# Token shift of a recurrent layer folded into split weights, in three of its matrix products

### Which function is being tuned?

```python
# b, l, e = 16 sequences, 128 positions, 256 features; DM = 32, h = 32 heads of s_ = 8
xa = _ln(x, ln1_w, ln1_b)
sx = jnp.concatenate([state[:, 1:2] - xa[:, :1], xa[:, :-1] - xa[:, 1:]], axis=1)
xxx = jnp.tanh((xa + sx * maa_x) @ maa_w1).reshape(b, l, 5, DM)
xxx = jnp.einsum('blfd,fde->blfe', xxx, maa_w2)
xm = xa[:, :, None] + sx[:, :, None] * (maa_stack + xxx)
...
x1 = x + og * g @ Wo.T
xc = _ln(x1, ln2_w, ln2_b)
sx2 = jnp.concatenate([state[:, 0:1] - xc[:, :1], xc[:, :-1] - xc[:, 1:]], axis=1)
xk2 = xc + sx2 * ffn_maa_k
xr2 = xc + sx2 * ffn_maa_r
rr = jax.nn.sigmoid(xr2 @ Wfr.T)
kk = jnp.square(jax.nn.relu(xk2 @ Wfk.T))
return x1 + rr * (kk @ Wfv.T)
```

### What does the change do?

The mixing network's input `xa + sx * maa_x` is never formed. With m the mixing vector, a weight W is split once into `own` = W - mW and `before` = mW; the product is then `own` against the columns 1 to 128 of `xa` plus `before` against the columns 0 to 127, accumulated in the same bank. The same holds for Wfk and Wfr. Each of the three products has twice the matmuls. GpSimd's `sx2` and VectorE's `mixin`, `xk` and `xr` go away; `sx` stays, as the mixes read it. The split is made by nine VectorE instructions between attention and the feed-forward block, and TensorE waits for it there.

```diff
         def difference(e):
             need(pool, s["z"], e.n * NM - NM)
-            need(pool, s["mixin"], e.n - 1)
             shift(e.n, xa[e.slot], sx[e.slot], "xa", "edge", "sx")
...
             if e:
                 difference(e)
-            if t:
-                need(pool, s["xk"], t.n)
-                shift(t.n, xa2, sx2, "xc", "edgec", "sx2")
             key_value(3)
...
+        def shifts(name):
+            own, before = shifted[name]
+            return [(wt, eb, l0) for eb in range(EB) for wt, l0 in ((own, 1), (before, 0))]
+
         def mixing(e):
-            pe.wait_ge(s["mixin"], e.n + 1)
-            for eb in range(EB):
-                nc.tensor.matmul(feat(e)[:, 0:N], maa1[:, eb, 0:128], mixin[:, eb, :], start=(eb == 0), stop=(eb == EB - 1))
-            for eb in range(EB):
-                last = nc.tensor.matmul(feat(e)[0:DM, N:2 * N], maa1[:, eb, 128:160], mixin[:, eb, :], start=(eb == 0), stop=(eb == EB - 1))
+            pe.wait_ge(s["xa"], e.n + 1)
+            pe.wait_ge(s["edge"], e.n + 1)
+            for c0, c1, rows, n0 in ((0, 128, 128, 0), (128, 160, DM, N)):
+                for k, (wt, eb, l0) in enumerate(shifts("maa")):
+                    last = nc.tensor.matmul(feat(e)[0:rows, n0:n0 + N], wt[:, eb, c0:c1], xa[e.slot][:, eb, :, l0:l0 + L1],
+                                            start=(k == 0), stop=(k == 2 * EB - 1))
             last.then_inc(s["maa"], 1)
...
             if t:
-                pe.wait_ge(s["xk"], t.n + 1)
+                pe.wait_ge(s["xc"], t.n + 1)
+                pe.wait_ge(s["edgec"], t.n + 1)
                 for ob in range(EB):
-                    for eb in range(EB):
-                        last = nc.tensor.matmul(pair(T7)[:, ob, :], w["Wfk"][:, eb, ob * 128:(ob + 1) * 128], xk[:, eb, :],
-                                                start=(eb == 0), stop=(eb == EB - 1))
+                    for k, (wt, eb, l0) in enumerate(shifts("Wfk")):
+                        last = nc.tensor.matmul(pair(T7)[:, ob, :], wt[:, eb, ob * 128:(ob + 1) * 128], xa2[:, eb, :, l0:l0 + L1],
+                                                start=(k == 0), stop=(k == 2 * EB - 1))
                 last.then_inc(s["kkp"], 1)
-                to_positions(xr, w["Wfr"], T6, "rrp")
+                for b in range(GB):
+                    for k, (wt, eb, l0) in enumerate(shifts("Wfr")):
+                        last = nc.tensor.matmul(T6[:, b * E1:(b + 1) * E1], xa2[:, eb, b, l0:l0 + L1], wt[:, eb, :],
+                                                start=(k == 0), stop=(k == 2 * EB - 1))
+                last.then_inc(s["rrp"], 1)
...
             scan(2)
-            if e:
-                mixing_input(e)
-            if t:
-                need(dve, s["rrp"], t.n)
-                dve.wait_ge(s["xc"], t.n + 1)
-                dve.wait_ge(s["sx2"], t.n + 1)
-                for dst, name in ((xk, "ffn_maa_k"), (xr, "ffn_maa_r")):
-                    for eb in range(EB):
-                        last = nc.vector.scalar_tensor_tensor(bl(dst[:, eb, :]), bl(sx2[:, eb, :]), v(name, eb), xa2[:, eb, :, 1:L1 + 1], ALU.mult, ALU.add)
-                last.then_inc(s["xk"], 1)
             scan(3)
...
             pe.wait_ge(weights_in, 16 * len(loads))
+            pe.wait_ge(shift_set, len(SHIFTS))
             first_group, rest = phases[2]["tensor"](pe)
...
+            for k, (name, mix, wt, _) in enumerate(SHIFTS):
+                own, before = env["g_shifted"][name]
+                i = VECS.index(mix)
+                for eb in range(EB):
+                    last = nc.vector.tensor_scalar(before[:, eb, :], wt[:, eb, :], env["g_vec"][:, eb, i:i + 1], None, ALU.mult)
+                last.then_inc(shift_scaled, 1)
+                dve.wait_ge(shift_scaled, k + 1)
+                nc.vector.tensor_tensor(own[:, :, :], wt[:, :, :], before[:, :, :], ALU.subtract).then_inc(shift_set, 1)
```

More of the change, by code:

```diff
@@ L662, in early_tiles @@
     xa = [keep(f"g_xa_{i}", [128, EB, GB, L1 + 1], F32) for i in range(2)]
-    mixin = keep("g_mixin", [128, EB, N], F32)
     th5, th5b = keep("g_th5", [128, N], F32), keep("g_th5b", [DM, N], F32)
     norms = [(keep(f"g_stats{i}", [128, GB, 6], F32), keep(f"g_mv{i}", [128, GB, 2], F32), keep(f"g_rstd{i}", [128, GB], F32)) for i in range(2)]
-    return x_in, st1, xn, sx, xa, mixin, th5, th5b, norms
+    return x_in, st1, xn, sx, xa, th5, th5b, norms
 def recurrent(nc, env):
@@ L697, in cols @@
         return tile[:, :, :].rearrange("p a n -> p (a n)")
-    x_in, st1, xn, sx, xa, mixin, th5, th5b, norms = env["early_tiles"]
+    x_in, st1, xn, sx, xa, th5, th5b, norms = env["early_tiles"]
+    shifted = env["g_shifted"]
     NZ = 4
@@ L722, in recurrent @@
     x1 = sb("g_x1", [128, GB, E1], F32)
-    xn2, xa2, sx2 = sb("g_xn2", [128, GB, E1], F32), sb("g_xa2", [128, EB, GB, L1 + 1], F32), t3("g_sx2t")
-    xk, xr, kk = t3("g_xk"), t3("g_xr"), t3("g_kk")
+    xn2, xa2 = sb("g_xn2", [128, GB, E1], F32), sb("g_xa2", [128, EB, GB, L1 + 1], F32)
+    kk = t3("g_kk")
     th2, y = sb("g_th2", [128, GB, E1], F32), sb("g_y", [128, GB, E1], F32)
@@ L747, in recurrent @@
     g_vin = [sem(f"g_vin{i}") for i in range(NU)]
-    names = ("stats aggr var rstd normed feat xa edge sx mixin maa th5 xxx z xm proj evac projg gth gsd ewd kv edge2 scan rs summed ruk cb "
+    names = ("stats aggr var rstd normed feat xa edge sx maa th5 xxx z xm proj evac projg gth gsd ewd kv edge2 scan rs summed ruk cb "
              "cv og cent sq var2 sd vg rgt rgtc rb on on2 gated wo x1 "
-             "stats2 aggr2 var3 rstd2 normed2 feat2 xc edgec sx2 xk kkp kkr kk rrp th2 fvp y fin").split()
+             "stats2 aggr2 var3 rstd2 normed2 feat2 xc edgec kkp kkr kk rrp th2 fvp y fin").split()
     s = {n: sem("g_" + n) for n in names}
@@ L1047, in affine @@
             need(act, s["sx"], e.n - 1)
-            need(act, s["mixin"], e.n - 1)
+            need(act, s["maa"], e.n - 1)
             need(act, s["xm"], e.n * NM - NM)
@@ L1115, in run @@
             if t:
-                need(act, s["xk"], t.n)
+                need(act, s["rrp"], t.n)
                 act.wait_ge(s["feat2"], t.n + 1)
@@ L1163, in edge @@
                 need(dve, s["sx"], e.n - 1)
+                need(dve, s["maa"], e.n - 1)
                 nc.vector.tensor_copy(xa[e.slot][:, :, :, 0], st1[e.slot][:, :, :]).then_inc(s["edge"], 1)
@@ L1170, in first_norm @@
             normalise(e.n, 0, x_in[e.slot], xn, "rstd", "normed")
[L1172 to L1176, removed]
-            for eb in range(EB):
-                last = nc.vector.scalar_tensor_tensor(bl(mixin[:, eb, :]), bl(sx[e.slot][:, eb, :]), v("maa_x", eb), xa[e.slot][:, eb, :, 1:L1 + 1], ALU.mult, ALU.add)
-            last.then_inc(s["mixin"], 1)
         def run(x, e, f, m, t):
@@ L1186, in mix @@
                     kind, eb = MIX_ORDER[i // EB], i % EB
+                    if i == 0:
+                        dve.wait_ge(s["sx"], f.n + 1)
                     need(dve, s["xm"], f.n * NM + i - NZ + 1)
@@ L1250, in edge @@
                 def edge():
-                    need(dve, s["sx2"], t.n)
+                    need(dve, s["rrp"], t.n)
                     nc.vector.tensor_copy(xa2[:, :, :, 0], st0[t.slot][:, :, :]).then_inc(s["edgec"], 1)
@@ L1281, in run @@
                 nc.vector.scalar_tensor_tensor(cols(out_t[t.slot]), cols(y), 0.5, cols(x1), ALU.mult, ALU.add).then_inc(s["fin"], 1)
-        return {NPAIR - 1: [lambda: first_statistics(first)], NPAIR: [lambda: first_norm(first)],
-                NPAIR + 1: [lambda: mixing_input(first)]}, lambda: iterations(dve, run)
+        return {NPAIR - 1: [lambda: first_statistics(first)], NPAIR: [lambda: first_norm(first)]}, lambda: iterations(dve, run)
     return {"tensor": tensor, "scalar": scalar, "vector": vector, "gpsimd": gpsimd, "sync": sync}
@@ L1319, in program @@
         env["g_hvec"] = sb("g_hvec", [128, EB, 2], F32)
+        SHIFTS = (("maa", "maa_x", env["g_maa1"], NMIX * DM), ("Wfk", "ffn_maa_k", env["g_w"]["Wfk"], E1), ("Wfr", "ffn_maa_r", env["g_w"]["Wfr"], E1))
+        env["g_shifted"] = {name: (sb("g_own_" + name, [128, EB, n], F32), sb("g_before_" + name, [128, EB, n], F32)) for name, _, _, n in SHIFTS}
         loads = [(env[name], W[name]) for name in shapes] + [(env["g_w"][name], W["g_" + name]) for name in MATS]
@@ L1322, in program @@
         ident_cast = sem("ident_cast")
+        shift_scaled, shift_set = sem("shift_scaled"), sem("shift_set")
         env.update(consts_in=consts_in, const_set=const_set, nconst=16 * 6)
```

### What did one profiled run look like?

One profiled execution on the slowest core, in us unless ns is written; L12 is line 12 of the kernel. 1 busy time (PEld: TensorE's weight loads), 2 busy tenths in 40 slices (PEclk: granted clock), 3 DMA queues, 4 the chain that ended last, 5 costly groups with the idle time before them and its releaser, 6 DMA issues. The chain is left out here.

```text
span 815.7 us, 11894 instructions
## 1 busy us (share of the span) xinstructions
PE 642.4 (79%) x3792; PEld 380.2 (47%) x3792; DVE 595.1 (73%) x1154; ACT 330.6 (41%) x607; POOL 295.8 (36%) x295
## 2 busy tenths in 40 slices
PE   0579999999999996878867778978787887865554
PEld 0335554555555432343544546554464555553333
DVE  6288888888888752755386887788798888877822
ACT  4116777777777783223311313322231332312122
POOL 2332233223321102331363574645457464534301
PEclk9989999999999996889877788787887978787576
DMA  6545555655564436361153232040412304040000
GB/s 208 133 128 130 151 153 161 156 153 150 159 155 132 116 103 184 115 169 51 40 130 86 58 86 71 14 117 26 117 40 62 81 14 114 17 116 27 0 14 13
DMA packets 84978, 80.56 MB, mean 99 GB/s; under 512 B 10688, under 2 KB 74560, under 8 KB 84928
## 3 DMA queue, kind: packets, MB, share of 16 engines
q1 hardware_dynamic: 79424, 73.38, 34.0%
q10 hardware_dynamic: 5504, 6.56, 2.7%
HBM read 48.19 MB, written 31.46 MB: 98 GB/s over the span
## 5 line engine op out<-in xcount | busy, mean ns | idle before, releaser
L294 DVE TENSOR_REDUCE mx<-bank 128x2 f32<-128x512 f32 x256 | 167.4, 685 | 39.0 <-PE bank L152 34.5
L234 ACT ACTIVATE prob<-bank 128x512 f32<-128x512 f32 x256 | 148.3, 599 | 66.0 <-PE bank L162 63.4
L152 PE MATMUL bank<-KS,QS 112*128 112x256 bf16 x512 | 103.6, 287 | 9.7 <-DVE mx L294 6.7
L1204 DVE TENSOR_TENSOR_SCAN g_S<-g_wS,g_a 128x256 f32<-128x256 f32 x128 | 106.0, 889 | 1.1
L162 PE MATMUL bank<-QS,KS 114*128 114x256 bf16 x512 | 97.9, 274 | 4.2 <-ACT prob L234 2.3
L853 POOL TENSOR_TENSOR g_xm<-g_z,g_xa 128x256 f32<-128x256 f32 x80 | 60.5, 781 | 88.3 <-DVE g_z L1190 88.3
L176 PE MATMUL bank<-prob,VA 128*32 128x256 f32 x1024 | 81.8, 391 | 0.4 <-ACT prob L234 0.4
L867 POOL TENSOR_TENSOR g_a<-g_vbc,g_k 128x1016 f32<-128x1016 f32 x32 | 79.3, 2480 | 2.3 <-DMA g_vbc<-v_scratch 2.3
L152 PEld LDWEIGHTS bank<-KS,QS 112*128 112x128 bf16 x512 | 38.2, 100 | 71.9 <-DVE mx L294 35.0
L344 POOL TENSOR_TENSOR parts<-rest,zero 128x512 bf16<-128x512 f32 x16 | 16.6, 1040 | 123.2 <-DVE rest L315 123.2
L948 PE MATMUL bank<-g_a,g_headsum 128*32 128x256 f32 x256 | 24.4, 458 | 44.8 <-DVE g_a L1207 44.8
(11 more groups left out here) (148 smaller groups left out, 1188.9 us busy)
## 6 DMA issues: line engine op xcount, KB each, us to landing
g_vbc<-v_scratch SPq DMA_DIRECT2D x32, 512.0 KB, 7.2
raw_scratch<-raw SPq DMA_DIRECT2D x16, 512.0 KB, 2.7
stack_scratch<-parts SPq DMA_DIRECT2D x32, 192.0 KB, 2.2
QS<-stack_scratch SPq DMA_DIRECT2D x32, 192.0 KB, 3.5
KS<-stack_scratch SPq DMA_DIRECT2D x32, 192.0 KB, 4.5
xin<-in_x_ctx ACTq DMA_DIRECT2D x16, 256.0 KB, 2.8
stack_scratch<-parts SPq DMA_DIRECT2D x32, 128.0 KB, 2.1
q_scratch<-qkvT SPq DMA_DIRECT2D x16, 128.0 KB, 2.4
```

The source lines that it names most:

```text
L152: last = nc.tensor.matmul(SM[hh][:, a * T:(a + 1) * T], QS[b.slot][0:SROWS, hh, 2 * tp + a, qb * 128:(qb + 1) * 128], KS[b.slot][0:SROWS, ...
L234: nc.scalar.activation(prob[u % NPROB][:, :, :].rearrange("p a t -> p (a t)"), SC[u % 2][:, :], ACT.Exp, scale=1.0 / math.sqrt(D0)).then_i ...
L294: nc.vector.tensor_reduce(mx[:, qb, NTILE * hh + 2 * tp:NTILE * hh + 2 * tp + 2], SM[hh][:, :].rearrange("p (a t) -> p a t", a=2), AX_X, A ...
L1204: last = nc.vector.tensor_tensor_scan(SS[i % 2][:, j, :], wS[m.slot][:, hb, :], aS[i % 2][:, j, :], 0.0, ALU.mult, ALU.add)
```

### How long did it take before?

| | |
|---|---|
| median of 3 runs | 815.59 us (812.87 to 816.7) |
| profiled execution, first to last instruction | span 815.7 us; no other time is given for it |
| TensorE matmul busy | 642.4 us (79%) |
| VectorE busy | 595.1 us (73%) |
| ScalarE busy | 330.6 us (41%) |
| GpSimd busy | 295.8 us (36%) |

### Faster or slower?

Slower: a run takes 4.4% more time than it did.

The kernel after takes 851.73 us (median of 4 runs, 851.02 to 852.32) against 816.09 us (812.87 to 816.7, 4 runs) of the kernel before on the same chip: a ratio of 1.0441, 95% interval 1.0409 to 1.0474. It is slower by 35.6 us, and the forecast was 819.0 us within 809 to 829. The profiled execution has a span of 850.5 us against 815.7.

A forecast was written before the change was run, and what follows sets the result against it. VectorE was to pace a full iteration up to the end of scan 2, TensorE from there. Five full iterations 6.5 us more, split 2 more, first iterations 4 less, last group 1 less: about 3.5 more, 819.0 us, range 809 to 829.

The forecast's parts named there:

- What VectorE saves behind scan 2 buys only the start of TensorE's run, not its end.: Full iteration: mixin's 3.30 us, then xk and xr, are saved, but the sums of unit 3 still follow TensorE's run.
- TensorE starts the three products 2.5 us earlier, and all ahead of them stays as it was.: Full iteration, behind the sums of unit 2: without the 2.58 us wait for mixin, TensorE may start at 675.4, not 677.94.
- The mixing network may lose 2 us to the half clock.: Mixing network in a full iteration: it ran at half clock before; if still half at its new start, another 2 us lost.
- The three products take 11 us and the run ends 0.5 to 2.5 us later.: Mixing network, Wfk and Wfr, doubled: about 3.6 us each, 11 with overheads; 0.5 to 2.5 us lost per full iteration.
- The first iterations give back 4 us and the split costs 2.: Before the full iterations: no Wfk there gives back about 4 us; splitting three weights takes about 3.5 us, costing 2 more.
- The last groups come out 1 us ahead.: Last group: doubling Wfk (3.78 us at low clock) and Wfr costs about what removed sx2, xk, xr gave: 1 us less.

### Why was the prediction wrong?

The main cause of the slowdown is the doubled TensorE work of the three products (mixing network, Wfk, Wfr), on the stretch where TensorE alone paces an iteration. With the second half of each split product left out the changed kernel took 802.2 us instead of 851.7; with nothing but the same products issued twice the old kernel went from 814.3 to 858.3 us. The first of these is 12 us faster than the old kernel, so the saving on VectorE and GpSimd is worth something where no matmuls are added. With them it bought only more waiting: in a full iteration VectorE waits about 11 us for TensorE ahead of the sum into og, where it waited 3. How much the doubling costs depends on two more things, a meeting of GpSimd with VectorE, which slow each other, and the clock. With GpSimd still forming an unread sx2 the changed kernel took 825.1 us, 9 us more than the old one, and with spare matmuls in TensorE's idle gaps 819.6 us, a ratio of 1.0031 (0.9996 to 1.0066) to the old one; both have all the doubled products.

The forecast had the direction and this mechanism, but only a part of its size: 0.5 to 2.5 us for each full iteration, about 1.3. It was 6.5 us (54.09 against 47.57): 3.45 us ahead of TensorE's run, for which the forecast had nothing, and 3.1 us in the run. Scan 2's multiply is the one that VectorE does behind the four scans of unit 2, for TensorE to sum. The run is what TensorE does from its end to the next sum into og, which closes the iteration: sums of unit 2, the three products, sums of unit 3. Point by point:

- *What VectorE saves behind scan 2 buys only the start of TensorE's run, not its end.* Right. The mixing network now starts 1.0 us behind the start of the sums of unit 2, where it had waited 3.2 us.
- *TensorE starts the three products 2.5 us earlier, and all ahead of them stays as it was.* This is the step that failed. The part ahead of the products was put at nothing without a reason. The signal that starts the run, the end of scan 2's multiply, came 3.45 us later in an iteration: 36.07 + 3.17 us behind og, against 34.34 + 1.45.
- Half of these 3.45 us is a meeting that the change made. With sx2 gone, GpSimd's key-value product of unit 3 starts earlier and falls on VectorE's multiply, which then takes 3.17 instead of 1.45 us. Before, that product fell on mixin, which took 3.30 us; where only Wfk and Wfr were folded and mixin was clear of it, mixin took 0.87. The forecast did not ask where the product behind the removed sx2 would land. With the unread sx2 the multiply was back at 1.45 us.
- The other half, 1.7 us, goes with the clock. Behind an idle time of about 4 us early in an iteration the clock fell to 0.50 and stayed there for 12 us with TensorE busy all the time, and the product with Wo took 3.5 us there instead of 1.99. Wo was slow in four of five full iterations, where it had been in two of five. In the one iteration after the change in which Wo took 1.99 us, the stretch up to the multiply was 33.7 us, as in the old kernel's (32.8 to 34.1); in the other four it was 36.7, and 35.4 in the old kernel's two with a slow Wo. The added matmuls bring this on: in the old kernel with the products issued twice and nothing moved it was four of five too, and the stretch was 35.63 us against 34.34. With spare matmuls in the gaps it was 34.42.
- *The mixing network may lose 2 us to the half clock.* Right: it took 5.93 us in the changed kernel, with a full clock 3.77. The forecast counted this loss in part only.
- *The three products take 11 us and the run ends 0.5 to 2.5 us later.* They took 13.0 us (5.93 + 3.65 + 3.45), and the run grew by 3.1 us. With spare matmuls in the two gaps where TensorE waits, the products ran at full clock, the run took 12.21 us instead of 14.85, and the kernel 819.6 us, although VectorE still met GpSimd.
- *The first iterations give back 4 us and the split costs 2.* At the first og the kernel was 3.6 us ahead instead of 2, but the parts were wrong. The split's nine instructions took 3.5 us on VectorE, as estimated, and TensorE waited for none of it: they were done at 301.2 us, when TensorE was still in the products of attention, which went on past 311 us. So the split cost none of the 2 us.
- *The last groups come out 1 us ahead.* They lost 5.7 us. The first iteration that has no new group to normalise lost 5.0 of them, which the forecast left out. In the very last group Wfk took 5.78 us for sixteen matmul records against 3.78 for eight, and the end came out 0.2 us ahead.

How much of the 6.5 us is which cause is not a clean sum, as each shifts the others. Removing the meeting returned 4.5 us an iteration, of which 1.7 is the multiply itself; restoring the clock returned 6.2 us; leaving out the added matmuls returned 7.4 us, with the meeting still there. Only folding the mixing network took 811.5 us and only folding Wfk and Wfr 833.4 us, together 16 us of loss where the full change lost 36. Why the half-clock stretch ends later once the added matmuls are there, although they stand elsewhere in the iteration, stays open.

The kernel with the unread sx2 comes to 825.1 us, and its full iterations are 2.0 us longer than the old ones, inside the 0.5 to 2.5 us of the forecast. It keeps the doubled products, and in it the key-value product no longer meets the multiply. That it lands there is in part luck, as its clock, the split and the last groups were not as forecast either.

### What carries over to other kernels?

Trading elementwise work for matmuls is paid where the next signal waits: find the wait that releases the next iteration, and count the added matmuls in full if it is TensorE's. Folding paid for the mixing network, where a wait for mixin and a scan's delay went away (811.5 us against 814.3), and not for Wfk and Wfr, where TensorE was already running back to back (833.4 us). When work is taken off GpSimd, look at what moves forward on it and which VectorE instruction it will run beside. On a core with idle gaps in TensorE, price the matmuls behind each gap at both levels of the clock.

### What did the runs show of the hardware?

- **GpSimd beside VectorE.** A multiply of two 128x1024 tensors on VectorE took 1.23 us alone and 3.17 us beside a GpSimd product of 128x1016, which itself took 2.71 instead of 2.33 us. Four scans took 2.44 us alone, 3.19 beside GpSimd's sx and 5.28 beside sx and the product of 128x1016. The Trainium skill, "GPSIMD Engine Reference", section 1 (Specifications), says that GpSimd shares its SBUF interfaces with VectorE and contends with VectorE instructions that have two SBUF inputs or are in a two-port mode. The traces agree: both slowed instructions have two SBUF inputs.
- **The clock follows what TensorE did before.** In the iteration shown of the changed kernel TensorE twice stood idle for about 4 us, and behind each gap the granted clock fell to 0.50 (1.2 GHz) and stayed there for 12 and for about 6 us of its work; with spare matmuls in the gaps it was at 0.96 over an iteration and full (2.4 GHz) through the mixing network, Wfk and Wfr. The Trainium skill, "TensorE: Matmul & The Clock Gate", section "Part 1: The HAM clock gate", says that the default state is the throttled one and that activity releases it. By that rule denser work would keep the clock up; the trace of the run with spare matmuls agrees. The change itself did not raise it: its added matmuls stood behind the gaps and not in them, and over four full iterations the clock was 0.81, against 0.80 before.
- **More work, less time.** Both useless additions to the changed kernel made it faster, by 26 us (sx2 on GpSimd) and 32 us (spare matmuls).
